# Causal attention with routed experts: other steps for GpSimd's row sends and weight splits

## The diff under test

Two constants are changed. `SPLIT_STEPS` holds, for each chunk of weights of a group, the steps at which its two splits stand in GpSimd's list; `SEND_STEPS` holds, for each row tile of a group, the steps of its two sends. The loads of row tiles and weights, and every operation, stay as they are.

```diff
-SPLIT_STEPS = [[13, 15], [17, 19], [27, 29]]
+SPLIT_STEPS = [[12, 14], [25, 27], [30, 32]]
 CHUNK_STEPS = [2, 3, 20]
 BUILD_STEP = 6
...
-SEND_STEPS = [(4, 6), (8, 10), (12, 14), (16, 18), (20, 22), (24, 26), (28, 30), (32, 34)]
+SEND_STEPS = [(4, 5), (6, 7), (13, 15), (16, 19), (24, 25), (27, 28), (30, 31), (33, 34)]
 ROWS_STEPS = [1, 1, 1, 1, 12, 16, 20, 24]
```

## What the kernel has to compute

```python
def reference(x, w_qkv, w_o, gate_w, gate_up_proj, down_proj):   # x: (4, 2048, 256) f32
    xn = layernorm(x)
    qkv = xn @ w_qkv                        # 16 heads of 16
    scores = q @ k.T / 16                   # causal: -1e30 above the diagonal
    attn = softmax(scores) @ v
    a = attn @ w_o
    w = softmax(xn @ gate_w.T)              # 8 experts, the top 2 kept, renormalised
    f = sum over the 2 experts of w_e * ((silu(xn @ gate_e) * (xn @ up_e)) @ down_e)
    return x + a + f
```

## Where the time went without the edit

| | |
|---|---|
| Time, median of 3 runs | 1998.92 us (1997.19 to 1999.82) |
| Profiled execution | 1999.52 us, span 1997.8 us |
| PE busy (TensorE matmul) | 1888.3 us (95%) |
| DVE busy (VectorE) | 1589.0 us (80%) |
| ACT busy (ScalarE) | 1542.7 us (77%) |
| POOL busy (GpSimd) | 781.4 us (39%) |
| Masks, L1372, POOL | 162.7 us in 256, 637 ns each |
| Row sends, L1241, POOL | 131.7 us in 128, 1029 ns each |
| Weight splits, L1359, L1363, L1361, POOL | 40.2 + 29.3 + 16.1 us, 32 each |

### Its profile

How to read it: one execution, slowest core, us unless ns; L and a number is a source line. 1 busy time by engine, 2 the same in 40 slices (tenths; PEclk the granted TensorE clock), 3 DMA queues, 4 the chain that set the end, 5 groups by cost and what they waited for, 6 DMA issues and landing times. The chain is left out here.

```text
span 1997.8 us, 55532 instructions
## 1 busy us (share of the span) xinstructions
PE 1888.3 (95%) x21036; PEld 941.2 (47%) x21037; DVE 1589.0 (80%) x1892; ACT 1542.7 (77%) x3285; POOL 781.4 (39%) x1140
## 2 busy tenths in 40 slices
PE   6997799999999999999999999899999979999997
PEld 3554233334333333333433333788788853343433
DVE  7775999999999999999999998343334339999994
ACT  4664298899899989999989898555455659999984
POOL 4443123131634435244362644233333444334340
PEclk9998599999999999999999999899999989999999
DMA  5886335221441414414244241656564435626242
GB/s 176 257 256 164 74 128 167 103 42 24 115 90 50 108 42 105 87 50 100 48 110 88 63 108 39 211 169 195 175 209 143 122 82 146 155 88 172 76 131 85
DMA packets 166539, 237.39 MB, mean 119 GB/s; under 512 B 22473, under 2 KB 121046, under 8 KB 166292
## 3 DMA queue, kind: packets, MB, share of 16 engines
q1 hardware_dynamic: 147652, 180.82, 34.9%
q0 software_dynamic: 13056, 33.71, 4.7%
q10 hardware_dynamic: 5584, 19.42, 2.5%
HBM read 131.36 MB, written 103.82 MB: 118 GB/s over the span
## 5 line engine op out<-in xcount | busy, mean ns | idle before, releaser
L1629 ACT ACTIVATE prob<-pS 128x512 f32<-128x512 f32 (+3 forms) x2560 | 1175.6, 537 | 132.7 <-PE pS L1698 111.6
L1428 DVE TENSOR_REDUCE part_max<-pM 128x2 f32<-128x1024 f32 (+1 forms) x1024 | 1150.7, 1184 | 74.2 <-PE pM L1670 51.8
L1715 PE MATMUL pO<-prob,v_op 128*32 128x128 f32 (+3 forms) x9344 | 677.3, 377 | 8.6 <-POOL prob L1372 6.8
L1698 PE MATMUL pS<-q_op,k_op 50*128 50x512 f16 (+3 forms) x2560 | 646.5, 354 | 3.1 <-ACT prob L1629 1.6
L1670 PE MATMUL pM<-k_op,q_op 48*128 48x512 f16 (+3 forms) x2560 | 555.3, 359 | 35.3 <-DVE part_max L1428 14.9
L1698 PEld LDWEIGHTS pS<-q_op,k_op 50*128 50x128 f16 x2560 | 185.1, 93 | 443.3 <-ACT prob L1629 375.7
L1372 POOL TENSOR_SCALAR_AFFINE_SELECT prob<-prob 128x512 f32<-128x512 f32 x256 | 162.7, 637 | 443.9 <-ACT prob L1629 442.7
L1715 PEld LDWEIGHTS pO<-prob,v_op 128*32 128x32 f32 x9344 | 198.0, 108 | 283.8 <-issue 202.9
L2045 PE MATMUL pGU<-xgT,v_low 128*128 128x256 f16 x1728 | 204.7, 276 | 6.6 <-issue 4.2
L1670 PEld LDWEIGHTS pM<-k_op,q_op 48*128 48x128 f16 x2560 | 137.5, 94 | 110.9 <-DVE part_max L1428 56.2
L2045 PEld LDWEIGHTS pGU<-xgT,v_low 128*128 x1728 | 168.6, 99 | 38.1 <-issue 10.6
(11 more groups left out here) (179 smaller groups left out, 1442.1 us busy)
## 6 DMA issues: line engine op xcount, KB each, us to landing
slot_d<-clear ACTq DMA_DIRECT2D x36, 516.0 KB, 2.7
split_d<-parts SPq DMA_DIRECT2D x64, 256.0 KB, 2.6
rows<-xn_d SPq DMA_DIRECT2D x64, 256.0 KB
v_low<-y_d SPq DMA_DIRECT2D x32, 512.0 KB, 6.2
q_op<-split_d SPq DMA_DIRECT2D x96, 128.0 KB, 4.7
k_op<-split_d SPq DMA_DIRECT2D x96, 128.0 KB, 7.5
rows<-slot_d SPq DMA_DIRECT2D x36, 258.0 KB
xg<-slot_d SPq DMA_DIRECT2D x36, 258.0 KB, 2.8
```

Of the source, the lines that this page charges most:

```text
L1428: nc.vector.tensor_reduce(part_max[c % 2][:, :, pairs[0], qt % QT, slot], pM[bank][:, :, 0:w], AX.X, ALU.max).then_inc(bank_read[bank], 1)
L1629: nc.scalar.activation(prob[s % RING][:, h, w0:CH], pS[score_bank(GH * s + h)][:, w0:CH], ACT.Exp, scale=kappa).then_inc(exp_done, 1)
L1698: nc.tensor.matmul(pS[score_bank(GH * s + h)][:, w0:CH], k_op[u][rows, i, kt * P:(kt + 1) * P], q_op[u][rows, i, c * CH + w0:(c + 1) * CH] ...
L1715: last = nc.tensor.matmul(pO[h * VW:(h + 1) * VW, w0:w1], v_op[u][:, kt, h, :], prob[s % RING][:, h, w0:w1], start=kt == 0 and w0 == 0, st ...
```

## Measured

Change in run time: +2.0%.

The changed kernel takes 2039.59 us (2034.12 to 2046.66, 4 runs) against 1999.37 us of the kernel before: a ratio of 1.0204, 95% interval 1.0176 to 1.0232. It is slower by 40 us. The profiled execution took 2042.51 us, with a span of 2040.8 us.

A forecast was written before the change was run, and what follows sets the result against it. The prediction took TensorE as the limit, with GpSimd counting only where TensorE stops for it. New stops of 14 to 20 us, partly made up by slack, against 7 us removed gave some 8 us net: 2007 us, range 1995 to 2018.

The forecast's parts named there:

- The place and the direction: GpSimd's second row tile delays the mask of step 8, stopping TensorE in nine groups; slower by over 0.2%: chance 0.63.
- the other side: Row loads land earlier or TensorE catches up within the group: no stop, about 1992 us; faster by over 0.2%: chance 0.17.
- The length of the stops: TensorE's new stop before the value product reading step 8's mask: 1.5 to 2.2 us in nine groups, 14 to 20 us.
- The sum: Over the nine groups: 14 to 20 us of new stops, some made up by slack, against 7 us removed; some 8 net.
- some of it made up afterwards: Part of the 14 to 20 us of TensorE stops, made up by slack the matmul rows don't show; no size given.
- The gain of the rest: TensorE's waits for diagonal tiles' masks (5.6 us) and before transposes of folded maxima (3.1): 8.7 us at most, likely about 7.
- the forecast's rows: TensorE's waits between 270 and 1180 us: 5.6 us in 9 for masks, 3.1 us in 4 before transposes.

## Looking back

### Why the prediction named the right stop and far too small a price

The forecast was 2007 us, some 8 us slower than before, within 1995 to 2018; the kernel took 2039.59, some 40 us slower.

**Main cause.** The change puts a second row tile's two sends into steps 6 and 7, ahead of the mask of step 8 in GpSimd's list; a value product of TensorE waits for that mask. GpSimd can only begin that work when the group's first row load lands, about 6 us after it is ready for it (58.0 us in 9 waits), so the mask is late, TensorE stops for 2.02 to 3.54 us in each of nine groups, and at seven of these stops its granted clock falls from 2.4 to 1.2 GHz for 6.8 to 13.7 us. That pair of sends moved alone in the kernel before gave 2050.01 us against 2000.49; put back alone in the changed kernel it gave 1986.07 us against 2039.59.

**The place and the direction: right.** It was forecast that the second tile would stand between the late row load and the mask, with a new stop in each of nine groups. Both are in the trace, and with the row loads issued ahead of the next operands, and the sends left where the change has them, the stops vanish and the kernel takes 1987.23 us. The forecast had named this as the way to the other side, at 1992 us.

**The length of the stops: near, but too short.** 1.5 to 2.2 us each and 14 to 20 us in all were forecast; they are 2.02 to 3.54 us each and 23.3 us in all.

**The step that failed: a stop of TensorE was priced at its length, and partly less.** The sum took each stop at 1.5 to 2.2 us and had some of it made up afterwards. Nothing was made up: a group without a stop takes 82.1 to 82.2 us (row loads issued earlier), and groups that kept the clock take 82.1 to 82.3 us from the end of a stop to the next one, behind stops of 2.02 and 2.26 us in the changed kernel and of 1.12 to 1.63 us with the copy of the next group's values moved behind the masks. And the larger term was missing: 85.3 us of the nine groups ran at 1.2 GHz. Groups of the changed kernel with 13.7 us at half clock took up to 87.8 us instead of 82.1, so at 0.41 us lost per microsecond the half clock cost an estimated 35 us. The sum in its place, by spans: 13.3 us won by the rest of the change (1997.8 to 1984.5 with the pair put back), 23.3 lost in stops, 35 in clock, which makes 45 us; the spans differ by 2040.8 - 1997.8 = 43.0. The kernel before had shown no fall of the clock at waits of up to 1.3 us in this phase. Just behind it, though, its trace shows one: in a wait of TensorE for the experts' first rows the clock fell to half, for 10.2 us. The wait (total us, times, longest) and a stretch of 1 us within it (start:end, length in us, PE busy and its matmuls, granted clock, DMA share, GB/s):

```profile
PE pXT L2033 <- DMA rows<-slot_d: 6.2, 1, 6.2
```

```profile
1250.00:1251.00 1.00, 0.00 (x0) 0.50 0.79 279
```

The forecast did not ask what a stop between these two lengths would do to the clock.

The Trainium skill, in "TensorE: Matmul & The Clock Gate", section "HAM oscillation — how this bites in real kernels", reckons the penalty as the throttled time times (1 - 1.2/2.4), half a microsecond for each at the lower clock. By that 85.3 us would cost an estimated 42.7 us. This trace shows somewhat less, 0.41 per microsecond; why it is less was not tried.

**The gain of the rest: too small.** 8.7 us at most, likely 7, were to be had from the waits for masks and before transposes. With the second tile's pair of sends put back 13.3 us came by the spans. TensorE's idle time from 270 us to its wait for the experts' first rows fell by 10.1 us of these, from 15.2 to 5.1; the forecast's rows ended at 1180 us and so left out the last group's waits of 1.2 and 0.4 us. The other 3.2 us were not traced to a row.

### What to carry to other kernels

When a stop of a busy TensorE is added or removed, read the granted clock behind it as well as the stop: here 23 us of stops brought another 35 us (an estimate) lost at half clock, which no row of waits shows. Before work is put into a gap of an engine that runs one list in order, look at when the first of it can begin, not only at how long the gap is; here the gap began with a wait of about 6 us for a load, and moving that load let the same placement run at 1987.23 us against 2000.49 of the kernel before. A change that is slower as a whole may hold a good part: all of it but one pair of steps gained 0.76%.

### What was not expected of the hardware

The clock does not fall by the length of the stop alone. A stop of 2.26 us in group 6 left it at 2.4 GHz, one of 2.26 us in group 9 was followed by 13.7 us at 1.2 GHz; with GpSimd's copy of the next group's values moved behind the masks, which made the stops shorter, one of 1.51 us was followed by 6.8 us at 1.2 GHz and one of 1.63 us by none. With such stops the time also varies more: six runs of that kernel lie between 2008.23 and 2027.97 us, four with the second tile's sends put back between 1984.19 and 1988.17. The spread goes with the clock in part: of the six, the longest has the lowest mean clock, 0.957, and the two shortest have the highest, 0.967 and 0.969. What else decides whether the clock falls was not tried and stays open.
